# Keys in permuted order, four placing DMAs for sixteen, and one maximum for two heads, in an attention and mixture-of-experts kernel

### Which function is being tuned?

```python
q = (hidden_states @ Wq).reshape(b, s, H, D).transpose(0, 2, 1, 3)      # H = 16, D = 64
k = (hidden_states @ Wk).reshape(b, s, HKV, D).transpose(0, 2, 1, 3)    # HKV = 4
v = (hidden_states @ Wv).reshape(b, s, HKV, D).transpose(0, 2, 1, 3)
q, k = _apply_rope(q, cos, sin), _apply_rope(k, cos, sin)
qg = q.reshape(b, HKV, G, s, D)                                         # G = 4
scores = jnp.einsum('bkgqd,bkpd->bkgqp', qg, k) * scale
scores = jnp.where(causal, scores, jnp.float32(-1e+30))
probs = jax.nn.softmax(scores, axis=-1)
out = jnp.einsum('bkgqp,bkpd->bkgqd', probs, v)
...
x = x + _layernorm(attention(_layernorm(x)))
x = x + _layernorm(ffn(_layernorm(x)))
```

### What does the change do?

**Keys in permuted order.** When ScalarE and POOL (VectorE for the first ones) split the roped keys into `kk` and `kl`, they now write them so that column 32 c + j of a tile holds key 4 j + c. The mask's columns follow. After the 32 x 32 transpose, piece c of source quarter a then belongs on partitions 4 j + c, so that one DMA takes a whole quarter: its 32 partitions with 4 pieces each go, in that order, to all 128 partitions. `move_folds` issues 4 DMAs of 128 pieces of 2,304 bytes in place of 16.

**All 18 blocks by VectorE.** TensorE no longer turns two of them; `turn_sums` turns only the reciprocal sums. `folded` grows, and `fold_small` has 2 to 8 blocks, where it had none to 6.

**One instruction for both heads.** One reduction takes the maxima of both heads of a big tile, over one PSUM tensor, and one transpose folds both; each waits for both heads. The semaphores `big_folded` and `small_folded` become one, `fold_done`. Some gate buffers move into `work` to make room.

```diff
@@ -32,11 +32,9 @@
-BY_PE = 2
-BY_DVE = BLOCKS - BY_PE
-FOLD_DMAS = QUADS * QUADS
+FOLDS = 2
...
@@ -97,6 +85,16 @@
+def key_order(x):
+    return x.rearrange("p (t j c) -> p t c j", j=QUAD, c=QUADS)
+def key_slots(x):
+    return x.rearrange("p (t c j) -> p t c j", j=QUAD, c=QUADS)
...
@@ -165,9 +163,8 @@
-        work = sb("work", [128, (BLOCKS + 2 * BY_DVE) * 128])
-        probs = work[:, 0:BLOCKS * 128]
-        folded = [work[:, (BLOCKS + i * BY_DVE) * 128:(BLOCKS + i * BY_DVE + BY_DVE) * 128] for i in range(2)]
+        work = sb("work", [128, 3 * BLOCKS * 128])
+        probs, *folded = [work[:, i * BLOCKS * 128:(i + 1) * BLOCKS * 128] for i in range(3)]
...
-        gw = sb("gw", [128, NE * CT])
-        gsum = sb("gsum", [128, CT])
-        rows = [ctx.enter_context(nc.psum_tensor(f"rows{h}", [128, S], F32)) for h in range(2)]
+        both_rows = ctx.enter_context(nc.psum_tensor("rows", [128, 2, S], F32))
+        rows = [both_rows[:, h, :] for h in range(2)]
...
@@ -334,17 +329,13 @@
             def move_folds(b, g, s):
-                src, dst = (x.rearrange("p (c k i) -> p c k i", c=QUADS, i=QUAD) for x in (folded[s % 2], probsT[:, s % 2, :]))
-                sp.wait_ge(big_folded, 2 * step_index(b, g, s) + 2)
+                dst = probsT[:, s % 2, :].rearrange("p (a x) -> p a x", a=QUADS)
+                src = folded[s % 2].rearrange("p (c x) -> p c x", c=QUADS)
+                sp.wait_ge(fold_done, FOLDS * step_index(b, g, s) + FOLDS)
                 sp.sem_inc(spacer, 1)
-                if s % STEPS_P:
-                    sp.wait_ge(small_folded, small_folds(b, g, s))
-                    sp.sem_inc(spacer, 1)
                 sp.wait_ge(pv_done, step_index(b, g, s) + 1)
                 for a in range(QUADS):
-                    for c in range(QUADS):
-                        sp.dma_start(dst[QUAD * c:QUAD * c + QUAD, a, SLOTS - BY_DVE:SLOTS, :],
-                                     src[QUAD * a:QUAD * a + QUAD, c, :, :]).then_inc(fold_in[s % 2], 16)
+                    sp.dma_start(dst[:, a, 2 * QUAD:], src[QUAD * a:QUAD * a + QUAD, :, :]).then_inc(fold_in[s % 2], 16)
...
@@ -514,13 +505,10 @@
-                pe.wait_ge(exp_done, 4 * sigma + 8)
-                for q in range(BY_PE):
-                    nc.tensor.transpose(proj_bank[:, q * 128:q * 128 + 128], probs[:, q * 128:q * 128 + 128], ident)
                 pe.wait_ge(sum_spread, sigma + 1)
                 for big in range(2):
                     inv = inv_wide[:, s % 2, 2 - 2 * big:4 - 2 * big, :].rearrange("p h d -> p (h d)")
-                    ins = nc.tensor.transpose(proj_bank[:, (BY_PE + big) * 128:(BY_PE + big) * 128 + 128], inv, ident)
+                    ins = nc.tensor.transpose(proj_bank[:, big * 128:big * 128 + 128], inv, ident)
...
@@ -759,8 +747,10 @@
-                dst = kk[0] if k < 2 else qh[0 if k < PROJ_A else 1]
-                A(dst[:, cols], roped[:, k % 2, :], ACT.Copy).then_inc(rope_high, 1)
+                if k < 2:
+                    A(key_slots(kk[0][:, cols]), key_order(roped[:, k % 2, :]), ACT.Copy).then_inc(rope_high, 1)
+                else:
+                    A(qh[0 if k < PROJ_A else 1][:, cols], roped[:, k % 2, :], ACT.Copy).then_inc(rope_high, 1)
...
@@ -768,26 +758,21 @@
-                    g1, s1 = earlier(g, s, 1)
-                    act.wait_ge(big_folded, 2 * sigma)
-                    if s1 % STEPS_P:
-                        act.wait_ge(small_folded, small_folds(b, g1, s1))
-                if not big:
-                    act.wait_ge(turn_full, sigma + 2)
+                    act.wait_ge(fold_done, FOLDS * sigma)
                 for h in range(2):
                     item, q = (0 if big else 2) + h, block_at(n, big, h)
-                    act.wait_ge(max_ready, 3 * sigma + min(item, 2) + 1)
+                    act.wait_ge(max_ready, 2 * sigma + item // 2 + 1)
                     A(probs[:, q * 128:q * 128 + width], (rows if big else turn_bank)[h][:, 0:width], ACT.Exp,
                       bias=neg_max[:, s % 2, item:item + 1], accum_out=exp_sum[:, s % 2, item:item + 1]).then_inc(exp_done, 1)
-                dst = probsT[:, s % 2, :].rearrange("p (c k i) -> p k c i", c=QUADS, i=QUAD)[:, 0:BY_PE + 2, :, :]
+                dst = probsT[:, s % 2, :].rearrange("p (c k i) -> p k c i", c=QUADS, i=QUAD)[:, 0:2, :, :]
-                A(dst, proj_bank[:, :].rearrange("p (k c i) -> p k c i", c=QUADS, i=QUAD), ACT.Copy).then_inc(turn_kept, 1)
+                A(dst, proj_bank[:, 0:256].rearrange("p (k c i) -> p k c i", c=QUADS, i=QUAD), ACT.Copy).then_inc(turn_kept, 1)
...
@@ -993,9 +981,12 @@
-                high, low = (kk[0], kl[0]) if k < 2 else (qh[p], ql[p])
-                P.tensor_tensor(low[:, cols], roped[:, k % 2, :], high[:, cols], ALU.subtract).then_inc(rope_low, 1)
+                if k < 2:
+                    P.tensor_tensor(key_slots(kl[0][:, cols]), key_order(roped[:, k % 2, :]), key_slots(kk[0][:, cols]),
+                                    ALU.subtract).then_inc(rope_low, 1)
+                else:
+                    P.tensor_tensor(ql[p][:, cols], roped[:, k % 2, :], qh[p][:, cols], ALU.subtract).then_inc(rope_low, 1)
...
@@ -1138,10 +1129,9 @@
-                for h in range(2):
-                    dve.wait_ge(rows_full, 4 * sigma + h + 1)
-                    V.tensor_reduce(neg_max[:, s % 2, h:h + 1], rows[h][:, 0:big_w * 128], AX_X, ALU.max, negate=True
-                                    ).then_inc(max_ready, 1)
+                dve.wait_ge(rows_full, 4 * sigma + 2)
+                V.tensor_reduce(neg_max[:, s % 2, 0:2], both_rows[:, :, 0:big_w * 128], AX_X, ALU.max, negate=True
+                                ).then_inc(max_ready, 1)
                 dve.wait_ge(rows_full, 4 * sigma + 4)
                 V.tensor_reduce(neg_max[:, s % 2, 2:4], small[:, :, 0:small_w * 128], AX_X, ALU.max, negate=True
                                 ).then_inc(max_ready, 1)
...
@@ -1153,24 +1143,22 @@
             def fold(s, first, end):
-                dst = folded[s % 2].rearrange("p (c k i) -> p k c i", c=QUADS, i=QUAD)[:, first - BY_PE:end - BY_PE, :, :]
-                return V.transpose(dst, probs[:, first * 128:end * 128].rearrange("p (k c i) -> p k c i", c=QUADS, i=QUAD))
+                dst = folded[s % 2].rearrange("p (c k i) -> p k c i", c=QUADS, i=QUAD)[:, first:end, :, :]
+                src = probs[:, first * 128:end * 128].rearrange("p (k c i) -> p k c i", c=QUADS, i=QUAD)
+                V.transpose(dst, src).then_inc(fold_done, 1)
             def fold_big(b, g, s):
                 n = s % STEPS_P
                 sigma = step_index(b, g, s)
-                    dve.wait_ge(fold_in[s % 2], fold_landed(b, g, s) - 16 * FOLD_DMAS)
-                for h in range(2):
-                    dve.wait_ge(exp_done, 4 * sigma + 5 + h)
-                    fold(s, block_at(n, 1, h), block_at(n, 1, h) + widths(n)[1]).then_inc(big_folded, 1)
+                    dve.wait_ge(fold_in[s % 2], fold_landed(b, g, s) - 16 * QUADS)
+                dve.wait_ge(exp_done, 4 * sigma + 6)
+                fold(s, block_at(n, 1, 0), BLOCKS)
             def fold_small(b, g, s):
-                n = s % STEPS_P
-                if n:
-                    fold(s, BY_PE, 2 * widths(n)[0]).then_inc(small_folded, 1)
+                fold(s, 0, 2 * widths(s % STEPS_P)[0])
...
@@ -1409,7 +1400,8 @@
-    cb[:, C_TRIQ:C_TRIQ + 128] = np.where(at[None, :] > at[:, None], MASKED, 0.0)
+    key_at = at.reshape(QUAD, QUADS).T.reshape(-1)
+    cb[:, C_TRIQ:C_TRIQ + 128] = np.where(key_at[None, :] > at[:, None], MASKED, 0.0)
```

More of the change, by code:

```diff
@@ L179, in build @@
         cb_raw = attnT[:, 2:4, :, :].rearrange("p s a t -> p (s a t)")[:, 0:C_BF]
-        ninth = [work[:, n * HALF:n * HALF + HALF] for n in range(9)]
+        ninth = [work[:, n * HALF:n * HALF + HALF] for n in range(10)]
         x2T = [raw[:, n, :] for n in range(2)]
@@ L538, in outputs @@
                     for h in range(2):
-                        at = slot_of(block_at(n, 1, h) + t)
+                        at = 2 + block_at(n, 1, h) + t
                         if t < small_w:
-                            gap = at - slot_of(block_at(n, 0, h) + t)
+                            gap = block_at(n, 1, h) - block_at(n, 0, h)
                             x, dst = blocks[:, at - gap:at + 1:gap, :, :], o_out[64 * h:64 * h + 64, 0:256]
@@ L557, in step @@
                 if depth > 0:
-                    turn_probs(b, *earlier(g, s, 1), last and s > 2)
+                    turn_sums(b, *earlier(g, s, 1), last and s > 2)
                 if depth > 1:
```

31 lines of the change are left out of this document (16 added, 15 removed).

### Where does the old version spend its time?

The page is one execution under the profiler, slowest core; times in us unless marked ns, Lnnn a source line. Parts: engine busy times, 40 slices in busy tenths (PEclk is TensorE's granted clock), DMA queues, the critical chain, the costliest instruction groups (busy, mean ns, idle before and its releaser), DMA issues.

```text
span 1919.3 us, 27681 instructions
## 1 busy us (share of the span) xinstructions
PE 1308.6 (68%) x8456; PEld 897.9 (47%) x8456; DVE 953.7 (50%) x1701; ACT 708.4 (37%) x1597; POOL 574.8 (30%) x573
## 2 busy tenths in 40 slices
PE   5666656667656566686666666676665665899997
PEld 3444444446434344474444444554443444656564
DVE  7544444444444444554444455644444454366765
ACT  4333333333333333333333233433333333334443
POOL 2323333322323233323333333223232321133332
PEclk7777777779777777797778787887777777999999
DMA  6444444544444444444444444434444444121211
GB/s 184 117 127 115 129 115 129 142 106 122 109 130 114 130 114 128 111 121 114 121 115 129 115 129 117 127 99 111 132 112 133 111 129 101 50 89 50 100 50 66
DMA packets 178752, 217.94 MB, mean 114 GB/s; under 512 B 72944, under 2 KB 95600, under 8 KB 177520
## 3 DMA queue, kind: packets, MB, share of 16 engines
q1 hardware_dynamic: 177472, 216.56, 42.2%
q10 hardware_dynamic: 1200, 0.39, 0.1%
HBM read 23.99 MB, written 2.23 MB: 14 GB/s over the span
## 4 chain that ended last, share of the span: by engine, by line
SPq 61%; PE 19%; issue 10%; DVE 6%; ACT 4%; DMA 1%; POOL 0%; POOLq 0%; ACTq 0%; DVEq 0%
SPq L346 53%; SPq L333 4%; PE o_out L545 4%; PE o_out L695 2%; PE o_out L462 1%; PE rows L445 1%; ACT work L780 1%; SPq L316 1%; PE rows L446 1%; PE rows L447 1%; PE rows L503 1%; PE proj_bank L462 1%; DMA probsT<-work 1%; DVE neg_max L1143 1%; SPq L354 1%
## 5 line engine op out<-in xcount | busy, mean ns | idle before, releaser
L545 PE MATMUL o_out<-probsT,v_g 128*64 128x128 f32 (+1 forms) x3328 | 482.4, 473 | 536.5 <-DMA probsT<-work 257.4
L545 PEld LDWEIGHTS o_out<-probsT,v_g 128*64 128x64 f32 x3328 | 342.7, 211 | 662.5 <-issue 467.4
L1157 DVE STREAM_TRANSPOSE work<-work 128x768 f32<-128x768 f32 (+5 forms) x352 | 317.6, 930 | 378.7 <-DMA probsT<-work 368.0
L1143 DVE TENSOR_REDUCE neg_max<-rows 128x1 f32<-128x1024 f32 (+3 forms) x256 | 249.8, 1017 | 200.6 <-PE rows L506 200.5
L780 ACT ACTIVATE work<-rows,neg_max 128x1024 f32<-128x1024 f32 (+3 forms) x256 | 242.5, 951 | 248.6 <-DVE neg_max L1143 248.6
L989 POOL TENSOR_TENSOR turned<-turned,cf 128x512 f32<-128x512 f32 x92 | 100.6, 1094 | 585.7 <-DMA turned<-raw 585.7
L1186 DVE TENSOR_TENSOR attnT<-o_out,probsT 128x256 f32 (+1 forms) x128 | 54.1, 423 | 260.4 <-PE o_out L545 260.3
L1006 POOL COPY inv_wide<-inv_sum 128x256 f32<-128x256 f32 x128 | 51.0, 398 | 420.4 <-DVE inv_sum L1152 420.0
L763 ACT ACTIVATE qh<-roped 128x512 fp32r<-128x512 f32 x62 | 39.1, 631 | 340.8 <-POOL roped L1024 340.6
L754 ACT ACTIVATE raw<-proj_bank 128x512 f32<-128x512 f32 x92 | 54.6, 594 | 231.5 <-PE proj_bank L447 231.0
L780 ACT ACTIVATE work<-small,neg_max 128x128 f32<-128x128 f32 (+3 forms) x256 | 133.4, 536 | 0.0
(11 more groups left out here) (186 smaller groups left out, 2016.0 us busy)
## 6 DMA issues: line engine op xcount, KB each, us to landing
probsT<-work SPq DMA_DIRECT2D x2048, 64.0 KB, 2.0
turned<-raw SPq DMA_DIRECT2D x188, 128.0 KB, 2.1
kk<-kk SPq DMA_DIRECT2D x16, 512.0 KB, 3.0
kl<-kl SPq DMA_DIRECT2D x16, 512.0 KB, 3.7
v_g<-v_all SPq DMA_DIRECT2D x32, 256.0 KB, 3.1
probsT<-scratch SPq DMA_DIRECT2D x4, 2048.0 KB, 7.1
attnT<-scratch SPq DMA_DIRECT2D x4, 2048.0 KB, 7.0
slab_a<-w_qk SPq DMA_DIRECT2D x15, 256.0 KB, 2.6
```

Of the source, the lines that this page charges most:

```text
L545: ins = mm(dst.rearrange("p (k c i) -> p k c i", c=QUADS, i=QUAD), v_g[p][:, t, :], x, start=t == 0, stop=t == big_w - 1)
L1143: V.tensor_reduce(neg_max[:, s % 2, h:h + 1], rows[h][:, 0:big_w * 128], AX_X, ALU.max, negate=True).then_inc(max_ready, 1)
L1157: return V.transpose(dst, probs[:, first * 128:end * 128].rearrange("p (k c i) -> p k c i", c=QUADS, i=QUAD))
```

### How long did it take before?

| | |
|---|---|
| time before, median of 3 | 1922.01 us (1920.81 to 1925.49) |
| the profiled execution | 1921.49 us, of which the span from the first to the last instruction is 1919.3 us |
| busy, share of the span | TensorE 68%, VectorE 50%, ScalarE 37%, GpSimd 30% |
| granted TensorE clock, mean | 0.816 of full speed |
| DMA | 217.94 MB, mean 114 GB/s |
| the placing DMAs (L346) | 2,048 of 64 KB |

### Did it help?

New time over old: 0.7485, so faster.

The changed kernel takes 1438.06 us (median of 4 runs, 1433.41 to 1447.0), the kernel before 1922.08 beside it: ratio 0.7485, with a 95% interval of 0.7445 to 0.7525. That is 484 us less, and 83 us more than the 1355 predicted: within the range of 1275 to 1500, and 8 us above the forecast band of 1285 to 1430. Its profiled execution took 1433.4 us, with a span of 1431.5.

The account below looks back on a forecast made before the run. SP's issuing of placing DMAs was taken to bound each step. Start 30.4, 127 steps of 7.3 us (927), uncovered work 95, end 298 and 2.2 around the span gave 1352.6, stated as 1355 us; range 1275 to 1500.

Parts of the forecast that it names:

- SP no longer bounds: SP's DMA issuing, 12.45 us a step before, would need 3.8 us of each step with swaps and bound nothing.
- The transfers: Four placing DMAs a step move 1.18 MB at 236 GB/s in 5.0 us, landing 6.7 us after the first issue.
- hidden, by 0.8 us at least: Placing DMAs land 6.7 to 7.7 us after first issue, before TensorE needs them for its outputs at 8.5.
- a part of 0.2 us: Allowance added to a step for meeting rings and the swap chain, including whatever the rope chain lacks.
- Rival B: Transfers set the step, queued behind swaps and copies: steps of 7.5 to 8.5 us, up to 1510 us; chance 0.10.
- VectorE's and ScalarE's ring: Each step's circle of maximum, exponentials, fold, outputs, small fold: 7.13 us, taken as 7.3 with TensorE's ring of 7.05.
- the merging's price: Merged two-head instructions leave VectorE idle until the second exponential ends: 1.6 us a step more than in two pieces.
- rival D: Merged instructions cost less and part of the other work hides: a step of 6.7 us, 1254 us; chance 0.07.
- The extra work: Output projections, value projections and norms that SP's issuing had hidden now lie on a ring: 95 us.
- The clock: TensorE, working about 78% of a step, was taken to run at full granted clock in attention.
- Rival A: TensorE's clock falls in part, every second step at half clock taking 9.6 us: 1501 us; chance 0.13.
- C: Each placing DMA spreads over only 4 engines, taking 2.95 us: steps of 12.5 or more, no faster; chance 0.04.

Follow-up runs that it names:

- e2_merge_only: Kernel before with only one maximum and one turning instruction for both heads of a big tile, its sixteen placing DMAs kept: 1925.58 us, ratio 1.0005.
- e6_spread_source: Changed kernel, each placing DMA reading every fourth partition instead of 32 neighbours, same bytes, values in wrong places (for time only): 1328.95 us.
- e10_order: Changed kernel with separate maximum and turning instructions for each head of a big tile, and placing DMAs in quarter order 0, 2, 1, 3: 1339.29 us.
- e12_order_merged: Changed kernel with only the order of its four placing DMAs altered, to quarters 0, 2, 1, 3: 1390.22 us.
- e4_two_queues: Changed kernel with placing DMAs of quarters 2 and 3 issued by ScalarE ahead of a step's exponentials, 0 and 1 by SyncE: 1548.83 us.
- e8_pairs_half: Changed kernel with separate maximum and turning instructions for each big-tile head, and placing DMAs carrying half of each row (for time only): 1246.78 us.
- e1_pairs: Changed kernel with one maximum and one turning instruction for each head of a big tile again, four placing DMAs kept: 1408.94 us.

### Why was the prediction right, and where it was off?

- **SP no longer bounds: right.** 53% of the chain became 7%, and e2_merge_only, which keeps the sixteen DMAs, keeps 51% and the old time. The term "4 issues, 0.65 each, 2.6 us" was too small: 4.7 us in SP's timeline, since an issue waits when the engines are behind. It is 2.5 us in e6_spread_source, where they are not.
- **The transfers: rate a little high, "hidden, by 0.8 us at least" wrong.** This is the step that failed. All traffic together moved at 236 GB/s, but the folds' own packets (2,304 bytes in 171.4 ns, on 16 engines) make 215 GB/s, so that the four take 5.5 us and not 5.0. From the issues and landings in the trace, the last of the four lands 8.6 us (median) after the first was issued, not 6.7, with 8.5 as the due time: nothing is left of the cover, and in 99 of 127 steps the outputs begin on that landing. In e6_spread_source it is 4.8 us. And only the folds' own due time was looked at; what shares the engines with them was priced at nothing, or as a part of 0.2 us: the exchanges (landing 2.1 us after issue in the kernel before, 2.7 in this), the loads of values (3.1 and 4.9), SP's next issues. How much of the 8.6 us each of them has, no run shows. e6_spread_source gives the price of it all: 109 us, 0.86 a step. Rival B, at 0.10 and up to 155 us, had the mechanism, and its sign, TensorE waiting for the placing DMAs in most steps, is what the trace shows.
- **The Trainium skill.** "SBUF — State Buffer", section on the DMA port swizzle, says that the partitions that a transfer spans decide how many of the ports it reaches, and 32 neighbours reach half. By that rule the estimate was 5.4 us and I moved rival B alone; the trace agrees, with 5.5 us by the packets, and so does e6_spread_source (packets 97 against 171 ns for the same bytes). The order of e10_order and e12_order_merged goes by the skill's split (partitions below 64 and from 64 on). The same page of the Trainium skill, section on two DMAs for both halves, says that two concurrent ones reached only 6% more than a single one, since they serialize: e4_two_queues agrees (184.9 ns a packet), but the order in one queue shortened packets from 171 ns to 149, and here the measurement decides.
- **VectorE's and ScalarE's ring: right in its pieces.** The maximum is 1.88 us in the median as priced, the wait for the second exponential 1.44 us (1.5 reckoned). Steps that nothing else holds up are 6.92 us on the mean (7.63, 7.13, 6.62 and 6.29 in e6_spread_source) against 7.3: 127 x 0.38 = 48 us too much. For the same work in two pieces the prediction had 5.5 us on VectorE; free steps of e8_pairs_half are 6.50, 5.96, 5.64 and 5.95, 6.0 on the mean, so the merging's price was about 0.9 us a step, not 1.6. (The 0.28 us given back that the expectations of e1_pairs and e8_pairs_half call the prediction's was only in its rival D.)
- **The rule of few instructions.** "VectorE: DVE Perf Modes", rules for kernel authors, of the Trainium skill asks for few Vector instructions; by it the merging would give 0.28 us a step back. Undoing it gained 29 us (change), 51 (with the new order, 1390.22 against 1339.29) and 89 (half of the bytes), and in e2_merge_only it did nothing: here the wait that a merged instruction brings was more than its fixed part, wherever it could show.
- **The extra work: too small.** In e6_spread_source first and last maximum are 1001.6 us apart; less 127 x 6.92 that leaves 123 where 95 were set. What this is made of was not measured; it is what remains.
- **The clock: nearly.** It was 0.93 in the window above, where full was taken. Windows of two outputs show the two cases (columns as above):

```profile
689.60:693.20 3.60, 3.58 (x28) 2.79 (x28) 1.51 (x1) 0.20 (x2) 0.00 (x0) 0.57 0.96 209
696.90:699.00 2.10, 2.10 (x25) 1.50 (x24) 1.75 (x2) 0.64 (x1) 1.12 (x2) 1.00 0.75 125
```

  The first comes after 4.05 us without work on TensorE, and runs for the most part at the lower of the clock's two levels, 1.2 GHz; the second is at 2.4 throughout. So late transfers cost clock too: the outputs take 335.2 us in all, and 296.0 in e6_spread_source. Rival A's every second step did not come in full: 36 of 127 outputs take over 3 us (10 in e6_spread_source). C (four engines, 100 GB/s) and D did not come at all.

The sum with what was measured: 1355 + 109 (transfers) - 48 (ring) + 28 (extra work) - 2 (end) = 1442, beside 1438. This is no proof of its own: the transfers' term is the difference of two runs, and the extra work is what the ring leaves of one of them. That the forecast was 83 us off and not more is in part luck: a ring set too long made up for some of the transfers.

### What carries over to other kernels?

When transfers lose their issue cost, look at their rate and at everything that shares the DMA engines with them, not at their own due time alone: here 1.18 MB a step came late for TensorE's outputs, and the small exchange ahead of it had no time to spare. Look at which partitions a transfer and its neighbours in the queue read, since the order of four DMAs was worth 48 to 70 us. An instruction that serves two heads saves its fixed part (0.16 us for the maxima: 1.88 us against twice 1.02) and costs the overlap of one with the other; in these runs it was free only behind another bound.

### What did the runs show of the hardware that I had not expected?

- The time that SP spends on an issue is no constant: the same DMA took 0.542 us at the least and 2.546 at the most, 1.162 in the median at a DMA share of 0.84, and 0.605 at 0.64.
- Two transfers from different halves of the partitions in two queues ran no faster than in one (184.9 ns a packet), but neighbours in one queue did (149).
- The exchange of a rope landed later from a queue of its own (5.0 us) than from the queue in which it goes ahead of the folds (2.7).
